# Softmax maxima of an attention stage: from one-column products to a transfer within SBUF, with a new order on TensorE

## The chip, the cores and the metric

One core of one Trainium2 chip runs the whole kernel, in one launch. The metric is device time in microseconds (us), from start to end of the execution, median of three runs.

## The reference

Four batches of a 512 x 512 matrix x (channels by positions) go through one residual block: an attention over 8 heads with 64 channels each, and then a feed-forward of 8 routed experts plus a shared one. Cut to what matters here:

```python
def _L0_xcond_ref(q, k, v, k_length):
    ...
    s = SCALE * jnp.log(k_length.astype(jnp.float32))[:, None, None, None]
    attn = jnp.einsum('bhdq,bhdk->bhqk', qh, kh)
    attn = jax.nn.softmax(s * attn, axis=-1)
    out = jnp.einsum('bhqk,bhdk->bhdq', attn, vh)
    return out.reshape(b, hd, lq)
...
x = x + _L0_xcond_ref(_layernorm(x, axis=-1), ctx_2048, ctx_2048, itok_B_779_1933)
x = x + _L0_ffn_ref(_layernorm(x, axis=-1), L0_ffn_gate_w, L0_ffn_w1, ...)
```

Keys and values are the same tensor. A query's maximum over the 512 keys is taken off its scores before the exponential, which keeps it in range and cancels in the quotient.

## The kernel before, in words

The program has two blocks with a barrier between them: `attention_block`, the first 260 us or so, and `experts_block`. The diff touches the first alone. Each engine has an instruction stream written by hand; they meet at semaphores, and an engine runs its own stream strictly in the written order.

There are 32 heads (4 batches of 8), taken in 16 pairs. A head is (i, p): pair i, half p (0 or 1). I call it head h = 2i + p. Buffers with a number in their name exist twice and go by p (or, for `v_t`, by the parity of i).

Precision: float32 products are made of rounded halves. `q_hi` is the layer-normed query rounded to float32r on 128 partitions (64 channels, twice), `k_hl` holds the keys' high half on partitions 0 to 63 and their low half on 64 to 127. `q_lo` is the query's low half on partitions 0 to 63, and its partition 64 is a row of the maxima with the sign turned; `k_h1` is the keys' high half with a row of ones at partition 64, so that one product adds the low part of the score and takes off the maximum.

What is done for one head, in order of dependence, with the engine and the line of the profile:

- SyncE (`load`) fetches `xd`, `kd` (one head each) and `k_rows` (a pair).
- VectorE `head_stats` (L505, L510) takes mean and variance; GpSimd `inverse_sigma` (L303, L305, L308) makes `rstd`. ScalarE `highs` makes the keys' high half (L382), `q_hi` (L385) and `k_h1` (L387). GpSimd `queries` makes the keys' low half in `k_hl` (L319) and the query's low half (L323, L327).
- TensorE `max_scores` (L639) makes the scores with queries on partitions, two chunks of 128 queries a half, in `ps_max` (one buffer, two banks); VectorE `take_max` (L524) reduces each half to columns of `qmax`.
- TensorE `spread_row` (L647) turns the four columns of `qmax` into one row in `ps_max`, by four products with one weight column each against a negated identity; ScalarE `max_row` (L391) copies the row into `q_lo`.
- TensorE `scores_high` (L659, four chunks of 128 keys, `ps_s`) and `scores_low` (L667) make the scores with keys on partitions. ScalarE `exponents` (L400, two halves) makes `probs`.
- TensorE `weigh_values` (L683, four chunks, each two float32 products) multiplies by values and ones, into `ps_o`. It waits for `v_made`: the pair's values are turned by VectorE in `values` (L518, two transposes a pair).
- VectorE `turn_sums` (L533) and, once a pair, `normalize` (L538, L541, L547) make `attn`; GpSimd adds it to `x1` (L336). Behind it, once a pair and for earlier pairs, run the second layer norm (`tile_stats` L553, `tile_norm` L417), a blockwise transpose through SBUF-to-SBUF transfers (`spread_blocks` L45, `tile_turn` L50) and `tile_copy` (L422).

The order on TensorE is that of `step(i, p)`: for head h it makes the high scores of h + 1, the first half of the maxima of h + 2, the low scores of h + 1, the first chunk of values of h, the second half of the maxima of h + 2, the three other chunks, and `spread_row` of h + 2. VectorE's `step` has, for head h: `turn_sums` of h - 1, first maximum of h + 2, `head_stats` of h + 3, second maximum of h + 2; then for p = 0 `normalize`, and for p = 1 `tile_stats`, `tile_turn` and, last, `values` of the next pair:

```python
            if p and within(i, p, -7):
                tile_turn(i - 3, 1 - b)
            if p and within(i, p, 1):
                values(i + 1, 1 - b, turns + b)
```

ScalarE's `step`: `numerators` of h - 1, `exponents` of h + 1, `highs` of h + 3, `max_row` of h + 2, and a tile of the second norm.

## Time and profile before

| what | value |
|---|---|
| median of 3 runs | 691.85 us (691.64 to 692.53) |
| the profiled execution's own time | 692.92 us |
| its span, first to last instruction | 690.9 us |
| mean granted TensorE clock | 0.985 |
| busy: TensorE, VectorE, ScalarE, GpSimd | 643.7, 573.7, 395.8, 346.7 us |
| attention block, by the timeline | to about 263 us |

Busy times are of the whole span. The line is the source line of the instruction; a matmul's duration contains its way through the array, so starts of successive matmuls, and not durations, tell what each costs in a dense row of them. "x6 2.74" in a timeline is six instructions from the start of the first to the end of the last. Idle time is given with what ended it. The granted clock is 1.00 for TensorE's full 2.4 GHz and 0.50 for 1.2 GHz.

### The profile page before, as it was taken

How to read it: one execution, taken by the hardware profiler on the slowest of the kernel's cores; microseconds unless marked ns; L12 is line 12 of the kernel's file. 1: busy time of each engine (PE TensorE's matmuls, PEld its weight loads, DVE VectorE, ACT ScalarE, POOL GpSimd, SP SyncE). 2: the span in 40 equal slices, each digit the busy share in tenths (PEclk: the TensorE clock that was granted, in tenths of full speed). 3: DMA queues.
4: the chain of work that ended last, by engine and by line, in shares of the span. 5: the costliest groups of instructions: out<-in, count | busy, mean ns of one | idle time of the engine just before them, and what ended most of it. 6: DMA issues, size and time to landing. Idle time of an engine off the chain costs nothing.

```text
span 690.9 us, 13079 instructions
## 1 busy us (share of the span) xinstructions
PE 643.7 (93%) x3644; PEld 521.9 (76%) x3644; DVE 573.7 (83%) x933; ACT 395.8 (57%) x568; POOL 346.7 (50%) x434
## 2 busy tenths in 40 slices
PE   3799999999999997999999999999999999999890
PEld 2466656666566624999999999999999999999880
DVE  5378899999999885887889989989899899895773
ACT  4577788878788773112265565565665665654100
POOL 5367878877787640064223534633435424212544
PEclk9999999999999999999999999999999999999995
DMA  6463444343443610302979999999999999963767
GB/s 205 130 199 108 130 129 131 115 141 116 145 129 117 221 64 28 127 1 65 253 226 308 290 305 285 288 305 294 285 298 297 297 294 288 296 207 104 248 210 273
DMA packets 90846, 137.34 MB, mean 199 GB/s; under 512 B 11096, under 2 KB 51032, under 8 KB 90816
## 3 DMA queue, kind: packets, MB, share of 16 engines
q1 hardware_dynamic: 83456, 112.84, 53.1%
q0 software_dynamic: 7360, 24.12, 10.5%
q8 instruction: 15, 0.25, 0.2%
q14 instruction: 15, 0.12, 0.1%
HBM read 99.70 MB, written 20.97 MB: 175 GB/s over the span
## 4 chain that ended last, share of the span: by engine, by line
PE 54%; DVE 4%; DMA 1%; issue 1%; POOL 0%; ACT 0%; POOLq 0%; DVEq 0%; ACTq 0%
PE ps_h L1404 12%; PE ps_h L1405 12%; PE ps_h L1406 12%; PE ps_y L1421 6%; PE ps_y L1422 6%; PE ps_y L1423 6%; DMA xt<-ys 1%; DVE x L1324 1%; PE ps_y L1431 1%; DVE x_lo L1147 1%; DVE g_f L1160 0%; DVE g_hi L1165 0%; DVE top_i L1198 0%; DVE xt L50 0%; DVE g_lo L1167 0%
## 5 line engine op out<-in xcount | busy, mean ns | idle before, releaser
L1404 PE MATMUL ps_h<-x_hi,w_hi 128*128 128x256 f32 x744 | 210.6, 283 | 2.0 <-DVE x_lo L1147 2.0
L1405 PE MATMUL ps_h<-x_lo,w_hi 128*128 128x256 f32 x744 | 210.1, 282 | 0.0
L1406 PE MATMUL ps_h<-x_hi,w_lo 128*128 128x256 f32 x744 | 209.2, 281 | 0.0
L1404 PEld LDWEIGHTS ps_h<-x_hi,w_hi 128*128 128x128 f32 x744 | 134.4, 181 | 3.8 <-DVE x_lo L1147 2.2
L1405 PEld LDWEIGHTS ps_h<-x_lo,w_hi 128*128 128x128 f32 x744 | 134.2, 180 | 1.2
L1406 PEld LDWEIGHTS ps_h<-x_hi,w_lo 128*128 128x128 f32 x744 | 134.9, 181 | 0.0
L683 PE MATMUL ps_o<-probs,v_t 128*128 128x512 f32 x256 | 120.1, 593 | 0.0
L1013 POOL DMA_INDIRECT ys<-y_sb,slots_out x46 | 50.5, 1099 | 88.2 <-ACT y_sb L1089 74.2
L524 DVE TENSOR_REDUCE qmax<-ps_max 128x2 fp32r<-128x1024 f32 x64 | 78.3, 1224 | 17.1 <-PE ps_max L639 14.8
L86 DVE TENSOR_TENSOR w_lo<-w_f,w_hi 128x1408 fp32r<-128x1408 f32 x50 | 79.0, 1617 | 1.1 <-ACT w_hi L75 0.3
L1078 ACT ACTIVATE silu<-ps_h 128x256 f32<-128x256 f32 (+1 forms) x93 | 33.7, 371 | 78.7 <-PE ps_h L1406 77.7
L683 PEld LDWEIGHTS ps_o<-probs,v_t 128*128 128x128 f32 x256 | 48.8, 190 | 36.1 <-issue 32.1
L400 ACT ACTIVATE probs<-ps_s,s_pair 128x1024 f32<-128x1024 f32 x64 | 67.8, 1110 | 12.2 <-PE ps_s L667 8.2
L1421 PE MATMUL ps_y<-w_hi,g_hi 128*128 128x512 f32 x186 | 74.1, 398 | 0.4 <-DVE g_lo L1167 0.3
L1422 PE MATMUL ps_y<-w_lo,g_hi 128*128 128x512 f32 x186 | 73.1, 393 | 0.0
L1423 PE MATMUL ps_y<-w_hi,g_lo 128*128 128x512 f32 x186 | 72.5, 390 | 0.0
L75 ACT ACTIVATE w_hi<-w_f 128x1408 fp32r<-128x1408 f32 x50 | 68.4, 1378 | 5.5 <-DMA w_f<-in_L_ffn_w_dram 4.8
L639 PE MATMUL ps_max<-k_hl,q_hi 128*128 128x512 f32 x128 | 52.0, 488 | 18.8 <-POOL k_hl L319 9.0
L1072 ACT ACTIVATE x_hi<-xt 128x512 fp32r<-128x512 f32 x62 | 38.2, 630 | 54.1 <-DVE xt L50 53.8
L1089 ACT ACTIVATE y_sb<-ps_y,slots_out 128x512 f32<-128x512 f32 x46 | 31.7, 689 | 64.2 <-PE ps_y L1423 59.6
L1003 POOL DMA_INDIRECT x_rows<-xn,slots_in x46 | 49.4, 1075 | 26.5 <-POOL slots_in L999 19.5
L639 PEld LDWEIGHTS ps_max<-k_hl,q_hi 128*128 128x128 f32 x128 | 22.6, 198 | 42.4 <-issue 29.9
(148 smaller groups left out, 1182.3 us busy)
## 6 DMA issues: line engine op xcount, KB each, us to landing
w_f<-in_L_ffn_w_dram SPq DMA_DIRECT2D x46, 704.0 KB, 4.3
w_f<-in_L_ffn_w_dram SPq DMA_DIRECT2D x23, 512.0 KB, 4.8
xt<-x_rows SPq DMA_DIRECT2D x184, 64.0 KB
xd<-in_x_dram SPq DMA_DIRECT2D x64, 128.0 KB, 2.6
kd<-in_ctx_dram SPq DMA_DIRECT2D x64, 128.0 KB, 2.6
xt<-ys SPq DMA_DIRECT2D x12, 512.0 KB, 5.7
w_f<-in_L_ffn_w_dram SPq DMA_DIRECT2D x23, 192.0 KB, 5.9
k_rows<-in_ctx_dram SPq DMA_DIRECT2D x64, 64.0 KB, 2.0
```

Of the source, the lines that this page charges most:

```text
L75: nc.scalar.activation(hi[:, :, :], f[:, :, :], ACT.Copy).then_inc(made, 1)
L86: nc.vector.tensor_tensor(lo[:, :, :], f[:, :, :], hi[:, :, :].bitcast(F32), ALU.subtract).then_inc(made, 1)
L400: nc.scalar.activation(probs[p][:, c, :], ps_s[:, c, :], ACT.Exp, scale=s_pair[:, bass.ts(i, 1)]).then_inc(exp_done, 1)
L524: nc.vector.tensor_reduce(qmax[p][:, 2 * half:2 * half + 2], ps_max[:, :, :], AX.X, ALU.max).then_inc(max_taken, 1)
L639: last = nc.tensor.matmul(ps_max[:, j, :], q_hi[p][:, bass.ts(2 * half + j, P)], k_hl[p][:, :], start=True, stop=True)
L683: last = nc.tensor.matmul(ps_o[p][:, :], v_t[b][:, c, p:p + 2, :], probs[p][:, c, :], start=c == 0, stop=c == KC - 1)
L1404: nc.tensor.matmul(acc, hi[:, c, cols], x_hi[b][:, c, :], start=c == 0, stop=False)
L1405: nc.tensor.matmul(acc, hi[:, c, cols], x_lo[b][:, c, :], start=False, stop=False)
L1406: last = nc.tensor.matmul(acc, lo[:, c, cols], x_hi[b][:, c, :], start=False, stop=c == KC - 1)
L1421: nc.tensor.matmul(ps_y[j][:, :], g_hi[0:r, m, tokens], hi[0:r, m, :], start=m == 0, stop=False)
L1422: nc.tensor.matmul(ps_y[j][:, :], g_hi[0:r, m, tokens], lo[0:r, m, :], start=False, stop=False)
L1423: last = nc.tensor.matmul(ps_y[j][:, :], g_lo[0:r, m, tokens], hi[0:r, m, :], start=False, stop=m == MH - 1)
```

## The change

The row of maxima is no longer made by TensorE and copied by ScalarE. Queries are taken in the maxima with a step of four (`chunk_keys(q_hi[p], ...)`), so that partition n of `qmax` holds the maxima of queries 4n to 4n + 3; a DMA, issued by ScalarE, writes the 128 x 4 numbers into the one partition of `q_lo`. The row of ones in `k_h1` is now -1, and `neg_ident` is gone. `scores_low` waits for the landing (`row_landed`), and so does the next `take_max` into the same `qmax`. `max_scores` no longer waits for the row; `scores_high` waits for the exponentials half by half. In ScalarE's step the transfer stands between the key's and the query's part of `highs`. In TensorE's step the four chunks of values now stand between the other products.

```diff
@@ block.scalar @@
-        def highs(i, p):
+        def key_high(i, p):
...
             nc.scalar.activation(k_hl[p][:, :], kd[p][:, :], ACT.Copy).then_inc(khi_made, 1)
+
+        def query_high(i, p):
+
             act.wait_ge(rstd_made, 2 * i + p + 1)
...
         def max_row(i, p):
-            act.wait_ge(row_ready, 2 * i + p + 1)
-            nc.scalar.activation(q_lo[p][DH:DH + 1, :], ps_max[0:1, 0, :], ACT.Copy).then_inc(row_made, 1)
+            act.wait_ge(max_taken, 2 * (2 * i + p) + 2)
+            act.sem_inc(act_passed, 1)
+            act.dma_start(q_lo[p][DH:DH + 1, :].bitcast(F32), qmax[p][:, :].bitcast(F32)).then_inc(row_landed[p], 16)
...
             if within(i, p, 3):
-                highs(*((i + 1, 1) if p == 0 else (i + 2, 0)))
+                key_high(*((i + 1, 1) if p == 0 else (i + 2, 0)))
             if within(i, p, 2):
                 max_row(i + 1, p)
+            if within(i, p, 3):
+                query_high(*((i + 1, 1) if p == 0 else (i + 2, 0)))
@@ block.vector @@
-            nc.vector.tensor_scalar(k_h1[p][DH:DH + 1, :], zeros_f[DH:DH + 1, :], 1.0, None,
+            nc.vector.tensor_scalar(k_h1[p][DH:DH + 1, :], zeros_f[DH:DH + 1, :], -1.0, None,
                                     ALU.add).then_inc(consts_made, 1)
...
             dve.wait_ge(max_ready, 2 * (2 * i + p) + half + 1)
+            if half == 0 and (not isinstance(i, int) or i >= 1):
+                dve.wait_ge(row_landed[p], 16 * i)
@@ block.tensor @@
-            if half == 0 and (p or not isinstance(i, int) or i >= 1):
-                pe.wait_ge(row_made, 2 * i + p)
             for j in range(2):
-                last = nc.tensor.matmul(ps_max[:, j, :], q_hi[p][:, bass.ts(2 * half + j, P)], k_hl[p][:, :],
+                last = nc.tensor.matmul(ps_max[:, j, :], chunk_keys(q_hi[p], 2 * half + j, P), k_hl[p][:, :],
                                         start=True, stop=True)
...
-        def spread_row(i, p):
-
-            pe.wait_ge(max_taken, 2 * (2 * i + p) + 2)
-            for c in range(KC):
-                last = nc.tensor.matmul(ps_max[0:1, 0, bass.ts(c, P)], qmax[p][:, c:c + 1], neg_ident[:, :], start=True,
-                                        stop=True)
-            last.then_inc(row_ready, 1)
...
-            if p or not isinstance(i, int) or i >= 1:
-                pe.wait_ge(exp_done, 2 * (2 * i + p))
             for c in range(KC):
+                if c % 2 == 0 and (p or not isinstance(i, int) or i >= 1):
+                    pe.wait_ge(exp_done, 2 * (2 * i + p) - 1 + c // 2)
...
-            pe.wait_ge(row_made, 2 * i + p + 1)
+            pe.wait_ge(row_landed[p], 16 * (i + 1))
...
                 scores_high(*following)
+            weigh_values(i, p, b, [0])
             if within(i, p, 2):
                 max_scores(i + 1, p, 0)
+            weigh_values(i, p, b, [1])
             if within(i, p, 1):
                 scores_low(*following)
-            weigh_values(i, p, b, [0])
+            weigh_values(i, p, b, [2])
             if within(i, p, 2):
                 max_scores(i + 1, p, 1)
-            weigh_values(i, p, b, [1, 2, 3])
-            if within(i, p, 2):
-                spread_row(i + 1, p)
+            weigh_values(i, p, b, [3])
```

TensorE before, in the step of a pair's first head (p = 0; `ps_o0` takes the values of head h, `ps_s` the scores of h + 1, `ps_max` the maxima of h + 2):

```order
L659 MATMUL ps_s<-q_hi1,k_hl1 128x512 [waits exp_done]
L659 MATMUL ps_s<-q_hi1,k_hl1 128x512 x3
L639 MATMUL ps_max<-k_hl0,q_hi0 128x512 [waits max_taken,row_made,qhi_made,klo_made]
L639 MATMUL ps_max<-k_hl0,q_hi0 128x512
L667 MATMUL ps_s<-q_lo1,k_h11 128x512 [waits qlo_made,kh1_made,row_made]
L667 MATMUL ps_s<-q_lo1,k_h11 128x512 x3
L683 MATMUL ps_o0<-probs0,v_t0 128x512 [waits sums_turned,exp_done,numer_made,v_made]
L639 MATMUL ps_max<-k_hl0,q_hi0 128x512 [waits max_taken,qhi_made,klo_made]
L639 MATMUL ps_max<-k_hl0,q_hi0 128x512
L683 MATMUL ps_o0<-probs0,v_t0 128x512
L683 MATMUL ps_o0<-probs0,v_t0 128x512 [waits exp_done]
L683 MATMUL ps_o0<-probs0,v_t0 128x512
```

TensorE in the changed kernel, the same step:

```order
L658 MATMUL ps_s<-q_hi1,k_hl1 128x512 [waits exp_done]
L658 MATMUL ps_s<-q_hi1,k_hl1 128x512
L682 MATMUL ps_o0<-probs0,v_t1 128x512 [waits sums_turned,exp_done,numer_made,v_made]
L646 MATMUL ps_max<-k_hl0,q_hi0 128x512 [waits max_taken,qhi_made,klo_made]
L646 MATMUL ps_max<-k_hl0,q_hi0 128x512
L682 MATMUL ps_o0<-probs0,v_t1 128x512
L666 MATMUL ps_s<-q_lo1,k_h11 128x512 [waits qlo_made,kh1_made,row_landed1]
L666 MATMUL ps_s<-q_lo1,k_h11 128x512 x3
L682 MATMUL ps_o0<-probs0,v_t1 128x512 [waits exp_done]
L646 MATMUL ps_max<-k_hl0,q_hi0 128x512 [waits max_taken,qhi_made,klo_made]
L646 MATMUL ps_max<-k_hl0,q_hi0 128x512
L682 MATMUL ps_o0<-probs0,v_t1 128x512
```

The instruction that waits for `v_made` has moved ahead of both halves of the maxima and of the low scores; the second half of the maxima has moved behind the third chunk of values.

VectorE's order is as before; in the changed kernel it reads, from the first maximum of a step with p = 1 to the values of the next pair:

```order
L533 TENSOR_REDUCE qmax1<-ps_max 128x2 [waits row_landed1,max_ready]
L512 BN_STATS stats0<-xd0 128x6 [waits x_landed0]
L517 BN_AGGR mv0<-stats0 128x2 [waits rstd_made,stats_raw]
L533 TENSOR_REDUCE qmax1<-ps_max 128x2 [waits max_ready]
L562 BN_STATS stats2<-x1 128x6 [waits rstd2_made,x1_made]
L565 BN_AGGR mv2<-stats2 128x2 [waits stats2_raw]
L50 STREAM_TRANSPOSE x_turned<-x_blocks0 128x4x128 [waits blocks_landed]
L525 STREAM_TRANSPOSE v_t0<-k_rows0 128x2x4x32 [waits pv_done,k_rows_landed0]
L525 STREAM_TRANSPOSE v_t0<-k_rows0 128x2x4x32
```

The values (`v_t0`) still come last, behind the second maximum.

ScalarE in the changed kernel, around the transfer:

```order
L407 ACTIVATE probs0<-ps_s,s_pair 128x1024 [waits s_ready]
L377 ISA
L379 ISA [waits k_landed0]
L380 ACTIVATE k_hl0<-kd0 128x512 [waits s_ready]
L391 ISA
L393 DMA q_lo1<-qmax1 1x128x4 [waits max_taken]
L384 REGISTER_ALU
L386 ACTIVATE q_hi0<-xd0,rstd0 128x512 [waits x_landed0,rstd_made]
L388 ACTIVATE k_h10<-kd0 64x512
```

The row (L393) stands ahead of `q_hi` now; before, its copy (L391) stood behind `k_h1`.

## Rows read from the trace of the kernel before

**Rows 1.** Busy time by stretch: attention's steady part (columns as in the page's engines).

```profile
100.00:150.00 50.00, 48.67 (x171) 31.03 (x170) 46.18 (x63) 40.96 (x57) 39.63 (x58) 1.00 0.44 132
```

**Rows 2.** Timeline of GpSimd, one pair, and its only wait for another engine, 100 to 200.

```profile
150.95 1.28 POOL L336 TENSOR_TENSOR x<-x,attn 128x512 f32 x1 [0.29 <-issue]
...
165.21 1.28 POOL L336 TENSOR_TENSOR x<-x,attn 128x512 f32 x1 [0.29 <-issue]
...
POOL var_e L303 <- DVE mv L510: 0.2, 1, 0.2
```

**Rows 3.** Timeline of TensorE, one steady head (start us, us, what).

```profile
157.57 1.02 PE L683 MATMUL ps_o<-probs,v_t 128*128 128x512 f32 x2
158.22 0.84 PE L639 MATMUL ps_max<-k_hl,q_hi 128*128 128x512 f32 x2
158.90 2.74 PE L683 MATMUL ps_o<-probs,v_t 128*128 128x512 f32 x6
161.07 0.80 PE L647 MATMUL ps_max<-neg_ident,qmax 128*1 128x128 f32 x4
161.71 1.28 PE L659 MATMUL ps_s<-q_hi,k_hl 128*128 128x512 f32 x4
...
163.61 1.10 PE L667 MATMUL ps_s<-q_lo,k_h 96*128 96x512 f32 x4
```

**Rows 4.** Timeline of TensorE, early heads: two starts of weighed values in a row.

```profile
37.62 1.02 PE L683 MATMUL ps_o<-probs,v_t 128*128 128x512 f32 x2
...
44.28 1.02 PE L683 MATMUL ps_o<-probs,v_t 128*128 128x512 f32 x2
```

**Rows 5.** Timeline of VectorE, two pairs: from the second maximum to the values.

```profile
151.81 1.23 DVE L524 TENSOR_REDUCE qmax<-ps_max 128x2 fp32r<-128x1024 f32 x1
...
155.03 1.13 DVE L518 STREAM_TRANSPOSE v_t<-k_rows 128x256 f32<-128x256 f32 x2
...
166.07 1.22 DVE L524 TENSOR_REDUCE qmax<-ps_max 128x2 fp32r<-128x1024 f32 x1
167.21 0.68 DVE L553 BATCH_NORM_STATS2 stats<-x 128x6 f32 x1
...
168.35 1.17 DVE L50 STREAM_TRANSPOSE x_turned<-x_blocks 128x512 f32<-128x512 f32 x1
169.41 1.11 DVE L518 STREAM_TRANSPOSE v_t<-k_rows 128x256 f32<-128x256 f32 x2
```

**Rows 6.** Timeline of VectorE: second maximum of p = 0, first of p = 1.

```profile
159.09 1.23 DVE L524 TENSOR_REDUCE qmax<-ps_max 128x2 fp32r<-128x1024 f32 x1
...
163.81 1.22 DVE L524 TENSOR_REDUCE qmax<-ps_max 128x2 fp32r<-128x1024 f32 x1 [0.20 <-PE ps_max L639]
```

**Rows 7.** Timeline of ScalarE: the query's high half.

```profile
160.97 0.82 ACT L385 ACTIVATE q_hi<-xd,rstd 128x512 fp32r<-128x512 f32 x1 [0.94 <-POOL rstd L308]
```

**Rows 8.** DMA: issue durations (ns) on SyncE, and issues with KB and us to landing.

```profile
L45 SPq DMA_DIRECT2D x_blocks<-x_hat x30: 596/602/642, 99.5 to 200.0; - x30
...
x_blocks<-x_hat SPq DMA_DIRECT2D x64, 64.0 KB, 2.2
...
len_i<-in_itok_B_dram SPq DMA_DIRECT2D x1, 2.0 KB, 2.6
```

**Rows 9.** Timeline of TensorE: values of pair 3's first head, and of the last pair.

```profile
72.06 1.02 PE L683 MATMUL ps_o<-probs,v_t 128*128 128x512 f32 x2
...
241.92 7.03 PE L683 MATMUL ps_o<-probs,v_t 128*128 128x512 f32 x16
```

**Rows 10.** TensorE after idle time, and stretches around it (granted clock third from the end).

```profile
263.79 1.01 PE L1431 MATMUL ps_y<-xt,gate_t 128*8 128x512 f32 x1 [4.44 <-PEq L1517]
...
655.00 0.39 PE L1404 MATMUL ps_h<-x_hi,w_hi 128*128 128x256 f32 x1 [1.99 <-DVE x_lo L1147]
...
263.00:267.00 4.00, 3.21 (x5) 0.58 (x6) 2.66 (x5) 2.67 (x5) 1.42 (x9) 0.57 0.02 4
...
652.00:656.00 4.00, 2.01 (x16) 1.78 (x15) 3.93 (x6) 0.38 (x1) 2.47 (x3) 0.98 0.78 249
656.00:660.00 4.00, 4.00 (x22) 3.91 (x21) 3.28 (x6) 0.33 (x1) 2.86 (x2) 0.60 0.40 151
```

More of the change, by code:

```diff
@@ L133, in attention_block @@
     gate_sb = sb("gate_sb", [E, L])
-    neg_ident = sb("neg_ident", [P, P], F32R)
     zeros_f = sb("zeros_f", [P, L])
@@ L177, in attention_block @@
     max_taken = sem("max_taken")
-    row_ready = sem("row_ready")
-    row_made = sem("row_made")
+    row_landed = [sem(f"row_landed{p}") for p in range(2)]
     v_made = sem("v_made")
@@ L389, in max_row, with highs @@
         def max_row(i, p):
-            act.wait_ge(row_ready, 2 * i + p + 1)
-            nc.scalar.activation(q_lo[p][DH:DH + 1, :], ps_max[0:1, 0, :], ACT.Copy).then_inc(row_made, 1)
+            act.wait_ge(max_taken, 2 * (2 * i + p) + 2)
+            act.sem_inc(act_passed, 1)
+            act.dma_start(q_lo[p][DH:DH + 1, :].bitcast(F32), qmax[p][:, :].bitcast(F32)).then_inc(row_landed[p], 16)
+        def highs(i, p):
+            key_high(i, p)
+            query_high(i, p)
         def exponents(i, p):
@@ L497, in _ @@
         for p in range(2):
-            nc.vector.tensor_scalar(k_h1[p][DH:DH + 1, :], zeros_f[DH:DH + 1, :], 1.0, None,
+            nc.vector.tensor_scalar(k_h1[p][DH:DH + 1, :], zeros_f[DH:DH + 1, :], -1.0, None,
                                     ALU.add).then_inc(consts_made, 1)
-        dve.wait_ge(ident_made, 1)
-        nc.vector.tensor_scalar(neg_ident[:, :], ident[:, :], -1.0, None, ALU.mult).then_inc(consts_made, 1)
         def head_stats(i, p):
@@ L692, in step @@
                 scores_high(*following)
+            weigh_values(i, p, b, [0])
             if within(i, p, 2):
                 max_scores(i + 1, p, 0)
+            weigh_values(i, p, b, [1])
             if within(i, p, 1):
                 scores_low(*following)
-            weigh_values(i, p, b, [0])
+            weigh_values(i, p, b, [2])
             if within(i, p, 2):
                 max_scores(i + 1, p, 1)
-            weigh_values(i, p, b, [1, 2, 3])
-            if within(i, p, 2):
-                spread_row(i + 1, p)
+            weigh_values(i, p, b, [3])
         pe.wait_ge(ident_made, 1)
-        pe.wait_ge(consts_made, 7)
+        pe.wait_ge(consts_made, 6)
         max_scores(0, 0, 0)
@@ L712, in _ @@
         max_scores(0, 0, 1)
-        spread_row(0, 0)
         scores_high(0, 0)
@@ L717, in _ @@
         max_scores(0, 1, 1)
-        spread_row(0, 1)
         for i in range(4):
@@ L728, in _ @@
             step(i, 1, i % 2, i // 2)
-        pe.wait_ge(row_made, NH)
+        pe.wait_ge(max_taken, 2 * NH)
         for q in range(dims["early_logits"]):
```

## Prediction

> **What bounds the kernel now.** I began with busy time by stretch. In attention's steady part TensorE is busy for 48.67 of 50 us, VectorE for 46.18, ScalarE for 40.96 and GpSimd for 39.63 [rows 1], which points at TensorE. The timeline of GpSimd says otherwise: from one residual addition (L336) to the next it takes 165.21 - 150.95 = 14.26 us, a pair's whole period, and in 100 us it waits 0.2 us for another engine, once [rows 2]. Its other gaps are waits for its own last result. So GpSimd sets 14.26 us a pair, and TensorE, with a slack of a few tenths, follows. Early heads are otherwise: there the second layer norm has not begun, GpSimd has less to do, and two heads' values start 44.28 - 37.62 = 6.66 us apart [rows 4], which is TensorE's own sum.
>
> What TensorE's instructions cost I take from starts within dense rows [rows 3]. Six value products span 2.74 us, the last of them 0.59 long: (2.74 - 0.59) / 5 = 0.43, so 0.86 a chunk and 3.43 a head. Four low-score products span 1.10, the last 0.40: 0.235 each, so 0.94 for four and 0.47 for two maxima; high scores cost the same in a dense row. 3.43 + 12 x 0.235 = 6.25. The four one-column products start 0.64 us ahead of the high scores [rows 3], which is the most that they can take; what they add to the head's sum is 6.66 - 6.25 = 0.41 [rows 3, 4].
>
> **What the change removes.** 0.41 us a head on TensorE and ScalarE's 0.59 us copy. In the steady part this is worth nothing, since GpSimd's chain has none of it. In the early heads it is on the path: three of them save 1.2 us (bounds 0 and 2: the steps on either side of those three). The transfer moves no data worth naming. Its issue takes an engine 0.60 us on SyncE [rows 8], and I take the same on ScalarE, which does not bound. Lost `neg_ident` and the sign: nothing, they are done once while TensorE waits for its first input.
>
> **What the change adds: a ring of TensorE and VectorE.** This decides. The first chunk of values of a pair waits for `v_made`, which VectorE signals last in its p = 1 step, after that step's second maximum. Before, this chunk came late and the second maximum early. Now the chunk is ahead of both maxima of its step, and the second maximum comes behind the third chunk. Follow one pair from the start of its first value chunk, 0. On TensorE: first maxima 0.86; second chunk 1.33; low scores 2.19; third chunk 3.13; second maxima 3.98; fourth chunk 4.46; high scores 5.31; the p = 1 head's first chunk 6.26; its first maxima 7.12.
>
> These wait for `q_hi`. The reduction starts 159.09 - 158.43 = 0.66 after the slot of its two products begins (157.57 + 0.86 = 158.43, rows 3, start of the reduction in rows 6) [rows 3, 6], so at 4.64, and ends at 5.87. Only then ScalarE issues the transfer (0.60) and makes `q_hi` (0.82 [rows 7]): 7.3, so the first maxima slip to 7.36. Then 0.47 + 0.86 = 8.69 for the low scores, 9.63 third chunk, 10.49 second maxima, 11.15 their reduction on VectorE.
>
> Is VectorE free by then? From the p = 0 second reduction to the p = 1 first it took 163.81 - 0.20 - 159.09 = 4.52 [rows 6], so 4.64 + 4.52 = 9.16, and on to the second 166.07 - 163.81 = 2.26 [rows 5, 6], at most: 11.4. It is a dead heat; I take 11.15 and keep 11.4 in the range.
>
> From that reduction to the end of the values took 155.03 + 1.13 - 151.81 = 4.35 and 169.41 + 1.11 - 166.07 = 4.45 in the two pairs shown [rows 5]: 4.40. The ring closes at 11.15 + 4.40 + 0.06 = 15.6 us against 14.26. TensorE has by then finished the fourth chunk and the high scores at 10.49 + 0.47 + 0.86 + 0.94 = 12.76 and stands idle for 2.8 us, once a pair. GpSimd starts to wait for `mv`.
>
> Without the 1.06 us of `tile_turn` (168.35 to 169.41 [rows 5]) the ring is about 14.5, so pairs ahead of 3 hardly notice; `tile_turn` starts in pair 3. From the values of pair 3 to those of pair 15 took 241.92 - 72.06 = 169.86 us [rows 9], twelve periods, the last a short one. Twelve rings are 187.2: **+17.3**.
>
> Early heads: **-1.2**. The end: before, from the last pair's first chunk only values are left, 7.03 us [rows 9]; now one low score stands among them: **+0.9**. What follows in the block (last norm, transposes, logits) waits for the last head's values and shifts as a whole, as do the experts behind the barrier. That makes +17.0 with TensorE at full clock.
>
> **The transfer's landing** must be there by the p = 1 low scores. Issued at 5.9, it has until 8.69, 2.8 us. The nearest rows: 64 KB from SBUF to SBUF lands 2.2 after issue, 2 KB in 128 pieces of 16 bytes, the same pieces, from HBM 2.6 [rows 8]. I take 2.4: hidden. In the other step it has over 4 us. Below 2.8 it is worth nothing either way, since the wait for `q_hi` does not depend on it; at 3.1 it costs 0.3 a pair, some 4 us in all, which I keep for the top of the range. Rows 8 show no price for small pieces. The Trainium skill (DMA: Bandwidth & Descriptors, Specifications) says that pieces under 512 bytes make the DMA engine read, modify and write. By that rule the landing could be later than either row, and a doubling to 4.4 would add 1.6 a pair; no row here shows such a cost for 16-byte pieces, so the sum goes by the rows.
>
> **The clock.** The ring's idle stretch has a second price. The granted clock fell to half (1.2 GHz) after TensorE had stood idle for 4.44 us (0.57 over 263 to 267) and again after only 1.99 us (busy 2.01 of 4 us, then 0.60 over 656 to 660) [rows 10]; no idle stretch of attention's steady part comes near. A fall took (1 - 0.57) x 4 = 1.7 and (1 - 0.60) x 4 = 1.6 us of full-speed work. An idle stretch of 2.8 us once a pair lies between the two that brought a fall, and the clock drops when the work has just resumed. Of a pair's 12.5 us of TensorE work 10.7 is in the ring (all but a fourth chunk and high scores), so a fall costs 1.7 x 10.7 / 12.5 = 1.5 a pair. With one fall in each of 13 pairs: **+19.5**. The idle stretch does not shrink by this, as its length is VectorE's 5.1 us less what TensorE does meanwhile, 2.3. The Trainium skill (TensorE: Matmul & The Clock Gate, Part 1: The HAM clock gate) has activity release a throttle that is the default; by that rule the idle stretches cost the clock, and the trace agrees, with 0.57 and 0.60.
>
> **Sum.** 692.92 (the profiled execution) + 17.3 - 1.2 + 0.9 + 19.5 = 729.4. The median of the runs shown is 1.07 lower than that execution: 728.
>
> **The rivals.**
> - *The ring, but the clock holds or falls in few pairs*: 691.85 + 17.0 = 709. For it: only one stretch as short as 2 us shows a fall, and 12.8 of 15.6 us stay busy. Against: that one was shorter than ours.
> - *GpSimd's chain stays the bound* and the kernel is faster. Place: the wait for `v_made`; price: nothing where VectorE's values arrive before TensorE needs them. It decides below a ring of 14.26, that is if 1.3 us of my 15.6 aren't there, say as reductions that start sooner or a turn that falls outside. Then early heads give 1.2 and the end up to 1.5 (the last heads lose 0.41 and the copy's wait each, less 0.9): about 689. Against: each term of the ring is a row.
> - *The landing is the bound*: at 4.4 us the low scores of p = 1 come at 10.3 and the ring is 17.2 with a longer or a second idle stretch; with the clock's fall about 748.
> - *The change doesn't do what it says*, the maxima being reduced late anyway and the removed products having been free: that is half of my forecast, not a rival. The steady saving on TensorE is nil.
>
> **How the numbers follow.** Ring with falls of the clock, 728: 0.60. Ring at full clock, or falls in under half the pairs, 703 to 717: 0.25. Landing late: 0.06. GpSimd still the bound, 689: 0.07, and no change by cancellation 0.02. The forecast's own range is 721 to 737: 0.25 more a pair for VectorE's dead heat adds 3, a late landing 4, one to three falls fewer take 1.5 each, and the ring's terms are good to 0.2 a pair. The range of 8 in 10 reaches down to the full-clock case: 705 to 738. A measurement of this kernel can tell some 0.2% (1.4 us) from no change. Faster 0.07, same 0.02, slower 0.91.
>
> **What would show it.** Busy GpSimd falls from 0.79 of the steady part toward 0.66, and it waits for VectorE's `mv`. TensorE waits at the first value chunk (L682) of each p = 0 head, for the value transposes (L525), 2 to 3 us, once a pair from pair 3 on. Pairs are 17.1 us apart (15.6 at full clock), those ahead of pair 3 about 14.3. The granted clock over attention is about 0.9 instead of 1.00, and falls right after these waits. The transfer lands in 2.2 to 2.6 us, and no one waits for it. The stretches behind the attention block look as before. I am wrong if no wait for `v_t` is there, if the pairs are 14.3 apart to the end, or if TensorE's waits are on `row_landed`.

## Result, and the profile after

The changed kernel takes **737.18 us** (median of 5 runs, 732.54 to 747.67), the kernel before 692.08 in the same comparison: ratio 1.0656, 95% interval 1.0614 to 1.0697, so 6.6% slower. The forecast was 728, its range 705 to 738. The profiled execution is the slowest of the five and counts as a slow one: 747.67 us, a span of 745.9 and a mean granted clock of 0.943, where the other four had 0.959 to 0.972. Times read from its trace must be set against 747.67, not against the median.

From the page of the changed kernel, its busy times and the group of the weighed values (L682), and then the same group (L683) from the page of the kernel before; the last column is TensorE's idle time ahead of it:

```profile
PE 657.9 (88%) x3516; PEld 534.1 (72%) x3516; DVE 562.4 (75%) x932; ACT 375.0 (50%) x536; POOL 349.4 (47%) x434
...
L682 PE MATMUL ps_o<-probs,v_t 128*128 128x512 f32 x256 | 147.3, 664 | 37.0 <-DVE v_t L525 34.2
...
L683 PE MATMUL ps_o<-probs,v_t 128*128 128x512 f32 x256 | 120.1, 593 | 0.0
```

Ahead of the value chunks TensorE did not idle before (0.0); now 34.2 of 37.0 us end with VectorE's value transposes. The stretches answer to [rows 1]; 340 to 690 lies behind attention:

```profile
100.00:150.00 50.00, 40.15 (x110) 26.44 (x109) 35.24 (x51) 30.18 (x42) 32.50 (x44) 0.89 0.32 92
...
340.00:690.00 350.00, 348.98 (x2472) 325.95 (x2471) 306.26 (x490) 185.89 (x274) 137.03 (x144) 1.00 0.81 251
```

In attention every engine is less busy than in [rows 1], GpSimd 32.50 of 50 us in place of 39.63, and the clock is at 0.89. Behind attention the clock stands at 1.00 and TensorE is busy for 348.98 of 350 us. From the first product that follows the last values to the end of the span it is 443.6 us, against 442.0 before, so the loss lies ahead of that. The waits from 60 to 300 us (line waited for, us in total, times, longest):

```profile
POOL var_e L301 <- DVE mv L517: 34.4, 13, 3.3
...
PE ps_o L682 <- DVE v_t L525: 33.6, 13, 2.9
...
PE ps_max L646 <- ACT q_hi L386: 4.3, 10, 0.5
...
PE ps_o L682 <- ACT numer L416: 2.8, 1, 2.8
```

GpSimd, which waited 0.2 us in 100 [rows 2], now waits for VectorE's `mv` in each pair, and TensorE for `v_t` once a pair. (The last row is pair 4, whose first chunk was released by ScalarE 0.3 us after `v_t` was ready.) The timeline of TensorE shows how one such wait goes on:

```profile
149.69 2.05 PE L682 MATMUL ps_o<-probs,v_t 128*128 128x512 f32 x2 [2.83 <-DVE v_t L525]
150.75 1.84 PE L646 MATMUL ps_max<-k_hl,q_hi 128*128 128x512 f32 x2
152.39 1.91 PE L682 MATMUL ps_o<-probs,v_t 128*128 128x512 f32 x2
153.31 2.69 PE L666 MATMUL ps_s<-q_lo,k_h 96*128 96x512 f32 x4
155.81 1.06 PE L682 MATMUL ps_o<-probs,v_t 128*128 128x512 f32 x2
156.31 1.03 PE L646 MATMUL ps_max<-k_hl,q_hi 128*128 128x512 f32 x2
...
221.32 2.05 PE L682 MATMUL ps_o<-probs,v_t 128*128 128x512 f32 x2 [2.81 <-DVE v_t L525]
239.14 1.12 PE L682 MATMUL ps_o<-probs,v_t 128*128 128x512 f32 x2 [2.90 <-DVE v_t L525]
```

After 2.83 us of idling two value products take 2.05 us instead of 1.02, the maxima 1.84 instead of 1.03 and the low scores 2.69 instead of 1.50, until about 155.8. The stretch by itself has a granted clock of 0.51:

```profile
145.00:149.00 4.00, 1.86 (x7) 1.19 (x5) 3.72 (x6) 2.91 (x5) 3.22 (x6) 1.00 0.58 169
149.00:154.00 5.00, 4.31 (x7) 2.17 (x7) 2.44 (x4) 0.79 (x2) 2.19 (x4) 0.51 0.40 133
```

So this is the lower of the two levels, 1.2 GHz. The waits do not all bring it: behind 2.90 us of idling at 239.14 the two products take 1.12. From the first value chunk of pair 3 to that of pair 14 the eleven periods sum to 196.4 us against 156.8 before; single ones are 16.1 to 19.4 us long, the three below 16.5 being those with no fall of the clock.

One thing was not foreseen. Twice early on, TensorE waits for the row itself:

```profile
21.44 2.10 PE L666 MATMUL ps_s<-q_lo,k_h 96*128 96x512 f32 x4 [5.22 <-DMA q_lo<-qmax]
...
55.36 2.09 PE L666 MATMUL ps_s<-q_lo,k_h 96*128 96x512 f32 x4 [3.87 <-DMA q_lo<-qmax]
```

And ScalarE's issues of the row, with issue durations in ns and the time to landing:

```profile
L393 ACTq DMA_DIRECT2D q_lo<-qmax x32: 476/477/546, 15.1 to 289.8; - x32
...
DMA to landing us min/median/max: 1.9/2.2/7.0
```

The median is the 2.2 us of a 64 KB block [rows 8], the longest is 7.0. Both late rows follow a load of 2 MB into `x1` (issued at 8.86 and 42.76), and the DMA engines are full at that time, with a share of 0.96 and 1.03:

```profile
16.00:22.00 6.00, 0.78 (x2) 0.54 (x2) 1.65 (x4) 0.00 (x0) 0.83 (x2) 0.78 0.96 256
46.00:52.00 6.00, 5.27 (x16) 3.03 (x14) 4.77 (x6) 3.70 (x6) 4.56 (x6) 1.00 1.03 345
```

The first three periods of the changed kernel are 14.91, 21.13 (with the second late row) and 14.86 us; before they were 13.57, 13.68 and 14.10.

### The profile page after: what moved, and what is told of

Its sections match the earlier page's. It is cut to its first block, busy times and chain, and to the rows that moved or that the text cites. A ratio compares the mean times of both kernels' runs of the same rounds, so it can differ in the third digit from the quotient of the medians.

```text
span 745.9 us, 12883 instructions
## 1 busy us (share of the span) xinstructions
PE 657.9 (88%) x3516; PEld 534.1 (72%) x3516; DVE 562.4 (75%) x932; ACT 375.0 (50%) x536; POOL 349.4 (47%) x434
## 4 chain that ended last, share of the span: by engine, by line
PE 48%; DVE 4%; DMA 2%; issue 1%; SPq 1%; POOL 1%; ACT 0%; POOLq 0%; DVEq 0%; ACTq 0%
PE ps_h L1401 10%; PE ps_h L1402 10%; PE ps_h L1403 10%; PE ps_y L1418 5%; PE ps_y L1419 5%; PE ps_y L1420 5%; DMA xt<-ys 1%; PE ps_y L1428 1%; DVE x L1321 1%; SPq L45 1%; DVE g_hi L1162 1%; DVE xt L50 1%; DMA x_rows<-xn,slots_in 0%; DVE x_lo L1144 0%; DVE g_lo L1164 0%
## 5 line engine op out<-in xcount | busy, mean ns | idle before, releaser
L682 PE MATMUL ps_o<-probs,v_t 128*128 128x512 f32 x256 | 147.3, 664 | 37.0 <-DVE v_t L525 34.2
L682 PEld LDWEIGHTS ps_o<-probs,v_t 128*128 128x128 f32 x256 | 52.6, 211 | 51.8 <-issue 34.9
L646 PE MATMUL ps_max<-k_hl,q_hi 128*128 128x512 f32 x128 | 72.2, 650 | 15.6 <-POOL k_hl L317 9.1
L646 PEld LDWEIGHTS ps_max<-k_hl,q_hi 128*128 128x128 f32 x128 | 38.8, 316 | 51.3 <-issue 41.4
L1000 POOL DMA_INDIRECT x_rows<-xn,slots_in x46 | 49.6, 1078 | 26.5 <-POOL slots_in L996 19.5
```

Source lines behind the costliest of these rows:

```text
L646: last = nc.tensor.matmul(ps_max[:, j, :], chunk_keys(q_hi[p], 2 * half + j, P), k_hl[p][:, :], start=True, stop=True)
L682: last = nc.tensor.matmul(ps_o[p][:, :], v_t[b][:, c, p:p + 2, :], probs[p][:, c, :], start=c == 0, stop=c == KC - 1)
```

## Experiments

Two theories stood against each other at first. **Ring**: second maxima, their reduction, the value transposes, the first value chunk and TensorE's own order close a ring longer than GpSimd's chain, and its idle time costs clock as well. **Transfer**: what costs is the DMA, its issue or its landing. All ratios are to the kernel before, run on the same chip beside the experiment; its median was 691.8 to 692.6.

### Cut the ring on VectorE's side

```diff
 def step(i, p, b, turns):            # VectorE
+    if p and within(i, p, 1):
+        values(i + 1, 1 - b, turns + b)
     if within(i, p, 2):
         take_max(i + 1, p, 1)
...
-    if p and within(i, p, 1):
-        values(i + 1, 1 - b, turns + b)
```

> The changed kernel with VectorE's transposes of a pair's values (v_t, L525) put ahead of the second maxima of its odd step, not behind them. Theory (a ring: second maxima on TensorE, their reduction, the value transposes, the first value chunk, and round again by TensorE's order): the ring is cut, the pairs go back to GpSimd's 14.3 us, TensorE no longer waits at L682 for v_t, and the total is 690 to 702 us; what stays above the kernel before are the landings of 7 us behind the two loads of 2 MB. Rival A, the transfers by themselves (issue on ScalarE, landing of 2 us): 725 to 745, as the changed kernel. Rival B, TensorE's order costs by itself, whatever VectorE does (its chunks wait for the exponents): pairs of over 15.5 us, 715 to 740.

Measured 703.78 us, ratio 1.0158 (1.0124 to 1.0191), 1.8 above the range that I gave. No wait for `v_t` is left, and the eleven periods sum to 156.7 us, 14.24 each, as before the change. From pair 2 to pair 3 it takes 13.06 us in place of 14.86, so the ring had ruled there too. Three waits for the row remain (TensorE's waits, 10 to 300 us):

```profile
PE ps_s L666 <- DMA q_lo<-qmax: 12.6, 3, 5.3
...
PE ps_max L646 <- ACT q_hi L386: 9.7, 19, 0.8
```

12.6 us of waits stand against 11.2 us more than the kernel before. The two figures need not agree: a wait can fall where the kernel before waits for something else, and a longer one is followed by products at half clock (0.51 over 55 to 60 us). Moving two transposes past one reduction gives back 33 us, so the ring holds, with TensorE's new order and the transfer both in place. Rivals A and B fall.

### Each half of the change alone

The transfer alone, with TensorE's step in the old order:

```diff
     if within(i, p, 1):
         scores_high(*following)
-    weigh_values(i, p, b, [0])
     if within(i, p, 2):
         max_scores(i + 1, p, 0)
-    weigh_values(i, p, b, [1])
     if within(i, p, 1):
         scores_low(*following)
-    weigh_values(i, p, b, [2])
+    weigh_values(i, p, b, [0])
     if within(i, p, 2):
         max_scores(i + 1, p, 1)
-    weigh_values(i, p, b, [3])
+    weigh_values(i, p, b, [1, 2, 3])
```

> The transfer of the maxima alone: the changed kernel with TensorE's steps in the old order (high half of the scores, first maxima, low half, first value chunk, second maxima, the other three value chunks). Ring theory: 690 to 702 us, pairs of 14.3 us, the landing taken in by slack. Rival A (the transfer costs by itself): 725 us or more. If the 7 us landings behind the 2 MB loads are what stays, the pairs 0 and 1 show waits of TensorE's second product into the scores for the row, of 3 to 6 us each, and the total is 4 to 10 us above what it would be without.

The order alone, on the kernel before. Its spread stays last in the step, and `scores_high` waits for the exponentials by halves:

```diff
+    weigh_values(i, p, b, [0])
     if within(i, p, 2):
         max_scores(i + 1, p, 0)
+    weigh_values(i, p, b, [1])
     if within(i, p, 1):
         scores_low(*following)
-    weigh_values(i, p, b, [0])
+    weigh_values(i, p, b, [2])
     if within(i, p, 2):
         max_scores(i + 1, p, 1)
-    weigh_values(i, p, b, [1, 2, 3])
+    weigh_values(i, p, b, [3])
     if within(i, p, 2):
         spread_row(i + 1, p)
```

> TensorE's new order alone: the kernel before, its maxima spread by one-column products as before (now at the end of a step, behind the fourth value chunk), and the value chunks and the two halves of the high products placed as in the changed kernel. Ring theory: the ring is there as in the changed kernel and holds the spread of 0.41 us a head besides, so pairs of 16 to 17 us at the full clock, falls of the clock as there, 730 to 760 us. Rival A (transfer costs): 690 to 700. Without the 7 us landings at the start it should be some 6 to 10 us below what the ring alone would add.

The transfer alone took 705.63 us, ratio 1.0190 (1.0147 to 1.0233), 3.6 above the range that I gave. Its three waits for the row are most of it:

```profile
21.70 2.09 PE L666 MATMUL ps_s<-q_lo,k_h 96*128 96x512 f32 x4 [5.32 <-DMA q_lo<-qmax]
54.50 2.10 PE L666 MATMUL ps_s<-q_lo,k_h 96*128 96x512 f32 x4 [3.88 <-DMA q_lo<-qmax]
...
246.53 2.09 PE L666 MATMUL ps_s<-q_lo,k_h 96*128 96x512 f32 x4 [3.54 <-DMA q_lo<-qmax]
```

Those are 12.7 us together against 13.1 us more in the total, and the eleven periods sum to 158.8 us, 2.0 more than before. The order alone took 736.18 us, ratio 1.0612 (1.0564 to 1.0661), within 1.0 us of the whole change, with no DMA in the ring. It waits less for `v_t` than the changed kernel (12 waits, up to 1.8 us), probably because the spreads fill some of the gap, and its eleven periods are as long, 198.4 us. The clock falls here as well, after as little as 1.56 us of idling (the stretch from 199.6 to 204.0 has a granted clock of 0.61):

```profile
199.65 1.97 PE L683 MATMUL ps_o<-probs,v_t 128*128 128x512 f32 x2 [1.56 <-DVE v_t L518]
```

So the order by itself makes a slow-down as large as the whole. The transfer by itself costs 13 us, mostly in three places, and that part had no term in the prediction. The two do not add up: 44 and 13 stand against 45 for both. Next to the new order the transfer thus costs about nothing in the total; the order alone has the spreads in its ring and no late rows, the changed kernel the reverse, but what each of these is worth was not measured apart.

### What the clock costs

The even step does the high scores more than once, which keeps TensorE at work just ahead of the wait. The earlier rounds' results are overwritten.

```diff
     if within(i, p, 1):
+        for again in range(3 if p == 0 else 0):
+            scores_high(*following, last_round=False)
         scores_high(*following)
```

> The changed kernel with the four high products of the scores done four times over, not once, in the even step of each pair (the earlier three rounds write the same scores and are overwritten): 12 more products of 512 columns a pair, some 2.9 us, at the place where TensorE waits for v_t. Clock theory: TensorE is not idle there any more, the granted clock stays above .98 through attention, the pairs take 16.0 to 16.7 us all through, and the total falls to 708 to 722 us although TensorE does 16 x 2.9 = 46 us more. Rival (the clock falls for another reason, or costs nothing here): the total is that of the changed kernel, 732 to 745; and if the wait was not idle time at that place but moved, up to 46 us more, 780.

Measured 729.80 us, ratio 1.0557 (1.0499 to 1.0614): faster than the changed kernel although TensorE does 46 us more, but 8 us above the range that I gave. The clock did stay at 1.00, so the excess is not the clock. The periods were 16.4 to 16.5 us. Whether that is the ring or the filled TensorE, the next run tells:

```diff
-        for again in range(3 if p == 0 else 0):
+        for again in range(2 if p == 0 else 0):
```

> As the kernel with the filled wait, but with two earlier rounds of the four high products in the even step and not three (8 products a pair, 1.9 us, not 2.9). With three, TensorE was busy 48.5 of every 50 us, so that it and not the ring may have set the 16.43 us of a pair. Ring and clock theory: the pairs take 16.1 to 16.2 us at a granted clock above .98, TensorE waits about 0.9 us a pair for v_t, and the total is 724 to 728, 10 to 13 below the changed kernel. If that much idle time is enough for the clock to fall, 730 to 738. If the ring is really 16.4 us long, 729 as before.

Measured 727.32 us, ratio 1.0508 (1.0476 to 1.0539). TensorE again waits about 1.0 us for `v_t`, at a clock of 1.00, and the period is still 16.4 (eleven sum to 180.0 us), where I had 16.1 to 16.2:

```profile
150.00:200.00 50.00, 45.69 (x147) 33.64 (x146) 38.20 (x55) 31.70 (x44) 34.17 (x50) 1.00 0.37 112
```

So **16.4 us is the length of the ring at full clock**. In the steady part this kernel is the changed one without its falls of the clock: by the medians they cost 737.18 - 727.32 = 9.9 us. That is a lower estimate, since ahead of pair 3 the added products themselves cost something (its first chunk starts at 79.88 us, in the changed kernel at 78.20), and in the last pair TensorE waits 2.7 us for a late row, in the changed kernel 0.25. In the two profiled executions it was 196.4 - 180.0 = 16.4 us in eleven pairs alone; the medians are the better measure.

### A shorter and a longer ring

The second maxima ahead of the third value chunk:

```diff
-    weigh_values(i, p, b, [2])
     if within(i, p, 2):
         max_scores(i + 1, p, 1)
-    weigh_values(i, p, b, [3])
+    weigh_values(i, p, b, [2, 3])
```

> The changed kernel with the second maxima on TensorE put ahead of the third value chunk, not behind it. Ring theory: the ring loses one value chunk (0.86 us and a slot), so the pair with an unlowered clock goes from 16.1 to 15.2 us, TensorE waits 1.9 us for v_t and not 2.8, the pairs with a lowered clock come down at least as much, and the total is 715 to 728. If the clock falls vanish with the shorter wait, 708 to 715. Rival (the clock alone, or the transfer, holds the pairs): 732 to 745.

Measured 723.83 us, ratio 1.0465 (1.0432 to 1.0499). Periods without a fall are 15.2 us, 1.2 less than 16.4, of which the value chunk is 0.9; TensorE's wait for `q_hi` is gone as well. Periods with a fall are 16.9. The wait is shorter and still brings the fall, here at 120.06 with two products in 1.89 us and not at 104.83:

```profile
104.83 1.10 PE L682 MATMUL ps_o<-probs,v_t 128*128 128x512 f32 x2 [1.95 <-DVE v_t L525]
120.06 1.89 PE L682 MATMUL ps_o<-probs,v_t 128*128 128x512 f32 x2 [2.02 <-DVE v_t L525]
```

The other way round, on the kernel with three rounds of filling, the two transposes of a pair are done a second time into a buffer that is never read:

```diff
+    for p in range(2):
+        nc.vector.transpose(v_spare[p]..., k_rows[b]...)
     for p in range(2):
         last = nc.vector.transpose(v_t[b]..., k_rows[b]...)
```

> The kernel with the filled wait (three rounds, 729.8 us, pairs of 16.43 us) with VectorE's two transposes of the values done a second time into a buffer that nobody reads, ahead of the real ones: 1.15 us more on VectorE in each pair. Ring theory: VectorE's share lies wholly on the ring, so the pairs grow by 1.15 to 17.5 to 17.6 us as long as the clock stays up, and the total by 15 x 1.15 = 17 to 745 to 749 us (more if the clock falls, TensorE then waits some 1.2 us a pair). Rival (TensorE's own work, 48.5 of 50 us, sets the pair there, with no ring): VectorE is busy 38 of 50 us and has room, so 730 to 734.

Measured 743.25 us, ratio 1.0763 (1.0736 to 1.0791). In the steady part the periods grew from 16.46 to 17.49 us at a clock of 1.00, by 1.03 us. The added transposes put off the real ones by 1.07 (165.69 to 166.76). VectorE is busy for 38 of 50 us there and the addition still shows nearly in full, which is what a ring does and an engine with room does not. The total is 13.5 us above its base, 11.5 of it in the eleven periods (191.8 us against 180.3), and 1.8 below the range that I gave, which counted 15 pairs.

### The wait for the query

On the kernel with two rounds of filling, `q_hi` ahead of the issue of the transfer on ScalarE:

```diff
-    if within(i, p, 2):
-        max_row(i + 1, p)
     if within(i, p, 3):
         query_high(*((i + 1, 1) if p == 0 else (i + 2, 0)))
+    if within(i, p, 2):
+        max_row(i + 1, p)
```

> The one before (two rounds of filling) with ScalarE's high part of the queries (q_hi, L386) put ahead of the issue of the row's transfer, not behind it. The first maxima of a step wait for q_hi by 0.3 to 0.5 us in about half of the pairs of the changed kernel, because the issue waits on ScalarE for the second maxima. If that wait lies on the ring, the pairs shorten from 16.1 to 15.7 to 15.9 us, 3 to 6 us in all (719 to 724); if it is taken in by the wait for v_t, no difference (within 2 us). The row is issued some 1.7 us later and its landing should still be hidden: a wait for it in each pair would make it slower, above 730.

Measured 724.66 us, ratio 1.0461 (1.0426 to 1.0497); periods 15.90 us in place of 16.42. The wait for `q_hi` lay on the ring, 0.52 us of it. The eleven periods sum to 174.4 us, 5.6 less, and the two profiled executions are 5.3 us apart, but the medians only 2.7, 0.7 short of what I expected; why the medians give less is open. Issued later, the row still lands in time in the steady part.

### The late rows

On the kernel with early value transposes, the two loads of 2 MB become eight of 512 KB (GpSimd's waits for `x1`, not shown, follow the pieces):

```diff
-        load_x1(slice(0, NT // 2))
+        load_x1(slice(0, 2))
         load(1, 1)
+        load_x1(slice(2, 4))
...
-        load_x1(slice(NT // 2, NT))
+        load_x1(slice(4, 6))
         load(3, 1)
+        load_x1(slice(6, 8))
         for i in range(4, 6):
             load(i, i % 2)
+            for t in (4 * i - 8, 4 * i - 6):
+                load_x1(slice(t, t + 2))
```

> The kernel with the early value transposes (703.8 us), with the two loads of 2 MB into x1 cut into eight of 512 KB, spread over the first six pairs. There TensorE waits three times for the row's transfer, 12.5 us in all: twice behind these loads, once at 247 us behind the loads of the shared weights. Theory (a row queues behind megabytes on the same DMA engines): the first two waits go or shrink to under 1 us each, the third stays, and the total falls by 6 to 9 us to 695 to 698. Rival (these landings are slow for another reason, such as the first use of the queue): no change, 702 to 705.

Measured 694.06 us, ratio 1.0033 (1.0014 to 1.0052); 9.7 us less than with the loads whole and 0.9 below the range that I gave. (One of its ten executions took 1269.92 us, which I cannot explain; the ratio is without it.) The waits at 21 and 55 us are gone but for 0.73 us. The third is there as expected:

```profile
17.09 2.10 PE L675 MATMUL ps_s<-q_lo,k_h 96*128 96x512 f32 x4 [0.73 <-DMA q_lo<-qmax]
...
234.91 1.33 PE L675 MATMUL ps_s<-q_lo,k_h 96*128 96x512 f32 x4 [2.98 <-DMA q_lo<-qmax]
```

It belongs to a row that ScalarE issued at 228.75, among loads of 2.1 MB of shared weights (issued from 227.19 to 229.3).

The 9.7 us are not all owed to the transfer. In the kernel before, VectorE waits too for an input behind the first load of 2 MB (waits from 10 to 300 us):

```profile
DVE stats L505 <- DMA xd<-in_x_dram: 5.0, 1, 5.0
```

With the transfer alone, in the old order, the first value chunk starts at 31.20 us in spite of a wait of 5.3 for the row; in the kernel before it starts at 30.71. With the loads in pieces it starts at 22.94, where the same kernel with whole loads has 27.44. So the pieces might shorten the kernel before as well. That was not run: from here on, kernels with small loads are compared with one that has large ones.

For the third row I put only the first of these loads there and the others one store later:

```diff
-        for n, w in enumerate((dram["sw1"], dram["sw3"], dram["sw2"])):
-            load_part(sp, weights, n, w, w_landed[n])
-        for t in range(NT - 4, NT):
+        load_part(sp, weights, 0, dram["sw1"], w_landed[0])
+        store(NT - 4, 0, 0)
+        load_part(sp, weights, 1, dram["sw3"], w_landed[1])
+        load_part(sp, weights, 2, dram["sw2"], w_landed[2])
+        for t in range(NT - 3, NT):
```

> The kernel with early value transposes and x1 in pieces (694.1 us), with the loads of the shared weights split too: the first of 704 KB where it was, the others one store later. There TensorE waits 2.98 us at 235 us for a row issued right behind these 2.1 MB. Theory (landing behind megabytes): that wait shrinks to under 1 us, the total falls by 2 to 3 us to 691 to 692.5, equal to the kernel before or up to 1 us under it. Rival: the later loads make the second and third weight splits late and give it back, 693 to 696.

Measured 695.42 us, ratio 1.0062 (1.0045 to 1.0078), no gain. That total lies in the range of the rival that I had named, weight splits that come too late; but from the last values on this kernel takes 442.0 us and the one with the loads together 441.9, so the splits are not it. The late row was not removed but moved: one issued at 237.38 now meets the postponed loads (236.23 to 237.67).

```profile
244.17 2.10 PE L677 MATMUL ps_s<-q_lo,k_h 96*128 96x512 f32 x4 [4.66 <-DMA q_lo<-qmax]
```

This fits the cause, as the wait follows the load. The shared weights' loads in small pieces were not tried.

### Is anything left to win?

On the kernel just described, and then on the kernel before, the float query is made by ScalarE and not by GpSimd:

```diff
             nc.scalar.activation(q_hi[p][:, :], xd[p][:, :], ACT.Identity, ...).then_inc(qhi_made, 1)
+            nc.scalar.activation(q_f[p][:, :], xd[p][0:DH, :], ACT.Identity, ...).then_inc(qf_made, 1)
...
-            nc.gpsimd.tensor_scalar(q_f[:, :], xd[p][0:DH, :], ...).then_inc(qf_made, 1)
```

> The one before with the float query q_f (L323 before, 0.87 us and a step of 0.2 a head on GpSimd) made by ScalarE behind q_hi, in two buffers. GpSimd's chain of 14.26 us a pair loses some 2.1 and is at 12.1; next are VectorE (busy 13.2 of 14.3 us a pair) and TensorE (13.3 before less the spread of 0.8, so 12.5). Expected: pairs of 13.5 to 13.9 us, 12 pairs times 0.4 to 0.7 = 5 to 9 us off, 683 to 688 us, the first version under the kernel before. Rival (ScalarE's share of the chain k_hl, row, q_hi gets longer and a new ring holds the pairs): 690 to 695.

> The kernel before with the same edit alone: q_f made by ScalarE in two buffers, spreads and the old order kept. It tells whether the transfer brings anything once GpSimd is no longer the bound. If VectorE sets the pair then (13.9), the same 687 to 690 us as with the transfer; if TensorE with its two spreads does (13.3 plus slots), 685 to 690; if freeing TensorE of 0.4 us a head is worth something, it is 2 to 5 us above the one with the transfer.

With the transfer it took 692.46 us, ratio 1.0014 (0.9996 to 1.0031): no difference from the kernel before can be told. Without it, in the kernel before, 699.35 us, ratio 1.0119 (1.0099 to 1.0139), slower. Neither came out as I had put it; the first fell in the range of its rival, a new ring through ScalarE. GpSimd did get its room, from 39.5 to 33.5 busy us in 50, yet the periods stayed at 14.2 us. The timeline of ScalarE shows what probably sets them now:

```profile
129.25 0.81 ACT L395 ACTIVATE q_hi<-xd,rstd 128x512 fp32r<-128x512 f32 x1 [1.07 <-DVE qmax L544]
...
135.76 0.48 ACTq L404 DMA_DIRECT2D q_lo<-qmax  x1
136.42 0.81 ACT L395 ACTIVATE q_hi<-xd,rstd 128x512 fp32r<-128x512 f32 x1 [1.10 <-DVE qmax L544]
...
143.47 0.81 ACT L395 ACTIVATE q_hi<-xd,rstd 128x512 fp32r<-128x512 f32 x1 [0.98 <-DVE qmax L544]
```

Read so, this is a second ring, one head long: `q_hi` waits behind the issue, the issue for the second reduction, that for TensorE's second maxima, which stand in order behind the first maxima, and these wait for `q_hi` (0.4 to 0.6 us each). Two rounds take 143.47 - 129.25 = 14.22 us. In the kernel before the periods rose to 14.70 with the same edit; TensorE's wait for ScalarE's row copy there went from 4.5 us in 12 waits to 9.9 in 23 between 60 and 230 us. `q_hi` ahead of the issue would open this second ring; that was not run, so the ring is read from the timeline and not shown by an experiment.

## Why the prediction came out as it did

**That it is slower, and by what mechanism: right.** The ring is there, it closes through the value transposes, GpSimd falls behind it and waits for `mv`, TensorE idles 2.8 us once a pair at L682, and the idling costs clock. Cutting the ring and lengthening it moved the time as a ring says, and filling its gap kept the clock up.

**The ring's length, 15.6 us: 0.8 too short.** At full clock it is 16.4. The waits for `q_hi` are 0.5 of this (15.90 with `q_hi` first), where I had 0.24. ScalarE's steps have gaps that I left out: at 151.11 the reduction ended, at 151.21 the issue began, `q_hi` ran from 151.87 to 152.68, and the maxima started at 152.92 (two rounds of filling). The closing step I put at 0.06 us. From the end of `v_t` to the first value product that is true of the changed kernel's pairs 1 to 3, 14 and 15 (0.05 or 0.06), which the program writes out one by one; in pairs 5 to 13, which run in its loop, it is 0.23 to 0.34. What the loop adds there was not tested. The rest of the working held. In the changed kernel the next head's first chunk comes at 84.55 - 78.20 = 6.35 us against 6.26. With two rounds of filling, in the pair from 145.15, the reduction of the p = 0 head's second maxima begins at 4.73 us against 4.64, that of the p = 1 head at 11.79 against 11.15, and from there to the end of `v_t` it takes 4.33 against 4.40. Twelve rings of 16.4 us less the 169.86 of before are +27, so this term of the sum, +17.3, was some 10 too small.

**The early heads, -1.2: no such saving.** I let the ring of 14.5 us hardly touch the pairs ahead of pair 3 and expected them 14.3 apart, but my own [rows 4] have two heads there at 2 x 6.66 = 13.3. The ring was longer than that: from pair 2 to pair 3 it took 14.86 us, against 14.10 before and 13.06 with the ring cut.

**The landing, "hidden": wrong for two rows.** I priced it by two rows with quiet queues [rows 8], and for the steady part that held (2.2 us median, no wait). But some rows of the 32 follow megabytes of loads: two in the changed kernel, 9.1 us of waiting, and three where the ring is cut, 12.6 us. Not all of this is added time, since the kernel before waits near the first of them for its own input. The range kept 4 us for a late landing. Both large loads stand in the code, and I did not ask what stands ahead of the row on the DMA engines at that moment. The 512-byte rule that I weighed plays no part that these runs show: rows of 16-byte pieces land in 1.9 to 2.2 us as soon as the engines are free. What the Trainium skill says in another place does (DMA: Bandwidth & Descriptors, Issuing engines are not separate DMA queues): transfers from all issuing engines share the same 16 DMA engines. By that rule a row issued on ScalarE meets SyncE's loads, and the trace agrees, with 7.0 us at the most, behind 2 MB, and 2.2 in the median.

**The clock, +19.5: it falls as I said, but costs about half.** I took a fall of 1.5 us in each of 13 pairs. In the profiled execution nine of twelve pairs show one, and the periods with one are 1.4 to 3.0 us over the 16.4, which makes 16.4 us in eleven pairs. By the medians all falls together cost 9.9 or somewhat more. The mean clock of the five executions goes from 0.943 to 0.972, so the falls probably vary from one execution to the next, which no step of mine had.

**The rivals.** "The ring, but the clock holds", 709, would have been some 727, as the kernel with the filling shows; its condition did not come about. "The landing is the bound", 748, was right that the landing can be late, and wrong in where: not in each pair, but at two rows, and at three in the kernels with the ring cut. "GpSimd stays the bound" needed a ring under 14.26.

**The sum.** By the medians it is 45.1 us. Estimated from the above, some 27 are the ring, 10 the clock, and the 8 that are left are late rows, early heads and the end, not measured apart. My 36.5 was 17.3 for the ring, 19.5 for the clock and -0.3 for early heads and end, with nothing for the rows. Misses of some +18 and one of -10 have partly cancelled, so 737 inside 705 to 738 owes something to luck.

## What to carry to other kernels

Before moving work on one engine, draw for each wait that it makes earlier what its producer waits for in turn, once round; a slack seen in the old order says nothing about the new one. Price a transfer by what else is on the DMA engines at its moment, first of all at a program's start and at changes of stage, not by its median landing. And an idle stretch of TensorE of 2 to 3 us once a period can cost more than its length, by slow products behind it; if it can't be removed, compare with a version that fills it before blaming anything else.

## What the runs showed of the hardware

- Idle stretches of 1.56 to 2.9 us in a steady period brought the granted clock to half, but not always: with the order alone 1.56 us ahead of 199.65 did; in the kernel with the shorter ring 1.95 us ahead of 104.83 did not and 2.02 ahead of 120.06 did; in the changed kernel 2.83 did and 2.90 at 239.14 did not. With 1.0 us of waiting a pair there was no fall in the steady part. In the changed kernel a fall meant some 3 us (at 187.15) to 6 us (at 149.69) at the lower level.
- More work made the program faster: 30 us of additional products in sixteen even steps took 9.9 us off the median.
- In the loop TensorE's first value product starts 0.23 to 0.34 us after the end of the VectorE instruction that releases it, outside the loop 0.05 to 0.06 us: on a ring a term of its own.
- A 2 KB row within SBUF lands in 1.9 us at best and in 7.0 at worst, where it follows a load of 2 MB issued by another engine.
- The weights' load of a stationary operand with a step of four takes 0.314 us (L646 with the ring cut, 60 to 240 us) in place of 0.188 (L639 before), and in dense rows it is hidden: a half of the maxima and the chunk beside it take 1.33 us, as I had predicted from the rows before.
